# Layer 0 of a two-layer Flamingo block: scores at an earlier station, five score buffers, two value banks, and down-projection pieces at other stations

### Which function is being tuned?

```python
# layer 0, attention: 16 heads of 32
q = query @ Wq.T + bq;  k = key @ Wk.T + bk;  v = value @ Wv.T + bv      # heads split off
rel = einsum('bhqd,bhkd->bhqk', q, k) * scale
threshold = top_k(rel, int(K * 0.1))[0][..., -1:]
attn = softmax(where(rel < threshold, -inf, rel))
out = einsum('bhqk,bhkd->bhqd', attn, v) @ Wo.T + bo
# layer 0, MLP: one expert for each batch
y = gelu(tokens @ w1 + b1) @ w2 + b2                                     # 512 -> 2048 -> 512

x = x + tanh(g_xattn[0]) * attention0(layernorm(x), ctx, ctx)
x = x + tanh(g_ffn[0])   * mlp0(layernorm(x))
# layer 1 follows: another cross-attention and a ternary MLP, untouched here
```

### What was edited?

The scores of a step move from station k = 15 + step to k = 13 + step (LAG 1 to 3, FIRST 15 to 13), their top-12 search from 15 + step to 14 + step (TOPK_AT), and the exponential, the mask and all behind them stay where they were. The score buffers go from three to five. The value product of odd tiles goes to bT[1] (bV), so it waits for the normalisation of the tile before the last, no longer for the last one; in exchange the transposes of the second layer norm move from bT[1] to bT[0], which the attention output's transposes use too, and stand two stations later (r = 14, 18, 22, 26 for 12, 16, 20, 24), with new waits between the two uses. The down-projection pieces stand at r = 1, 2, 3, 4, 6, 7, 8, 10, 11, 12, 14, 15, 18, 20, 22, 24 (before: 1, 2, 3, 4, 5, 6, 8, 10, 11, 12, 14, 15, 16, 18, 19, 20), and a turn has 43 stations for 41. No arithmetic is added or taken away.

```diff
--- before.py
+++ after.py
@@ -36,13 +36,17 @@
 NM = F // P
 W2_LAG = 4
 
-LAG = 1
+AO_T, WO_AT, RES_AT, NORM_AT, XT_AT, XLOW_AT = 8, 9, 10, 11, 14, 15
+AO_BEFORE = [sum(4 * u + AO_T <= 4 * t + XT_AT for u in range(NT)) for t in range(NT)]
+X_BEFORE = [sum(4 * u + XT_AT < 4 * t + AO_T for u in range(NT)) for t in range(NT)]
+LAG = 3
 FIRST = NM - LAG
+TOPK_AT = FIRST + 1
 REAR = NM - 1
-STATIONS = REAR + STEPS + 10
-DOWN_AT = [REAR + n for n in (1, 2, 3, 4, 5, 6, 8, 10, 11, 12, 14, 15, 16, 18, 19, 20)]
+STATIONS = REAR + STEPS + XLOW_AT - 3
+DOWN_AT = [REAR + n for n in (1, 2, 3, 4, 6, 7, 8, 10, 11, 12, 14, 15, 18, 20, 22, 24)]
 MLP_AT = [[k] if k < NM else [NM + DOWN_AT.index(k)] if k in DOWN_AT else [] for k in range(STATIONS)]
-NSC = 3
+NSC = 5
 
 HD = 64
 R = 64
@@ -168,6 +172,7 @@
         bT = [pb("bT0"), pb("bT1")]
         bS, bP, bO, bY = pb("bS"), pb("bP"), pb("bO"), pb("bY")
         bQ = [bS, bY]
+        bV = [bO, bT[1]]
         bM = [pb("bM0"), pb("bM1")]
 
 
@@ -320,7 +325,7 @@
             def turn(b, c):
                 def x_high(n):
                     wait(act, xt_ps, b, n + 1)
-                    t, u = n % NT, (1 + n if n < NT else 1)
+                    t, u = n % NT, (1 + n if n < NT else 0)
                     xt = xta if n < NT else xtb
                     if n == NT and c is not None:
                         wait(act, h_ps, c, NM)
@@ -385,14 +390,14 @@
                         if i >= 2:
                             wait(act, o_ps, b, i - 1)
                         nc.scalar.activation(pt[i % 2][0:KEYS], four(bP[0:KEYS, :]), ACT.Copy).then_inc(pt_copy.sem, 1)
-                    if r % 4 == 0 and 0 <= (r - 8) // 4 < NT:
-                        t = (r - 8) // 4
+                    if (r - AO_T) % 4 == 0 and 0 <= (r - AO_T) // 4 < NT:
+                        t = (r - AO_T) // 4
                         wait(act, ao_ps, b, t + 1)
                         if t:
                             wait(act, y_ps, b, t)
                         nc.scalar.activation(aot[0][:], four(bT[0][:]), ACT.Copy).then_inc(ao_hi.sem, 1)
-                    if r % 4 == 1 and 0 <= (r - 13) // 4 < NT:
-                        x_high(NT + (r - 13) // 4)
+                    if (r - XLOW_AT) % 4 == 0 and 0 <= (r - XLOW_AT) // 4 < NT:
+                        x_high(NT + (r - XLOW_AT) // 4)
                     if k == STATIONS - 2:
                         wait(act, h_ps, b, 0)
                         w1_high(b, 0)
@@ -447,12 +452,15 @@
 
             def turn(b, c):
                 def x_transpose(n):
-                    u = 1 + n if n < NT else 1
+                    u = 1 + n if n < NT else 0
                     wait(pe, xn_done, b, n + 1)
-                    if u == 2:
+                    if n == 1:
                         wait(pe, cx_lo, b, 1)
-                    elif n >= 2:
-                        wait(pe, x_lo, b, n - 1 if n < NT else n)
+                    elif 2 <= n < NT:
+                        wait(pe, x_lo, b, n - 1)
+                    elif n >= NT:
+                        wait(pe, ao_lo, b, AO_BEFORE[n - NT])
+                        wait(pe, x_lo, b, n)
                     for k in range(NK):
                         ins = nc.tensor.transpose(bT[u % 2][:, k * P:(k + 1) * P], xn[n % 2][:, k * P:(k + 1) * P], ident[:])
                     ins.then_inc(xt_ps.sem, 1)
@@ -514,33 +522,32 @@
                         i = r - 3
                         t, g = i // NG, i % NG
                         wait(pe, pt_copy, b, i + 1)
-                        if g == 0 and t:
-                            wait(pe, o_norm, b, t)
+                        if g == 0 and t >= 2:
+                            wait(pe, o_norm, b, t - 1)
                         for j in range(HG):
                             col = (g * HG + j) * HD0
-                            ins = mm(bO[:, col:col + HD0], pt[i % 2][0:KEYS, j, :], v[0:KEYS, col:col + HD0],
+                            ins = mm(bV[t % 2][:, col:col + HD0], pt[i % 2][0:KEYS, j, :], v[0:KEYS, col:col + HD0],
                                      start=True, stop=True)
                         ins.then_inc(o_ps.sem, 1)
-                    if r % 4 == 0 and 0 <= (r - 8) // 4 < NT:
-                        t = (r - 8) // 4
+                    if (r - AO_T) % 4 == 0 and 0 <= (r - AO_T) // 4 < NT:
+                        t = (r - AO_T) // 4
                         wait(pe, o_norm, b, t + 1)
-                        if t == 0:
-                            wait(pe, x_lo, b, NT)
-                        else:
+                        wait(pe, x_lo, b, NT + X_BEFORE[t])
+                        if t:
                             wait(pe, ao_lo, b, t)
                         for k in range(NK):
                             ins = nc.tensor.transpose(bT[0][:, k * P:(k + 1) * P], ao[:, k * P:(k + 1) * P], ident[:])
                         ins.then_inc(ao_ps.sem, 1)
-                    if r % 4 == 1 and 0 <= (r - 9) // 4 < NT:
-                        t = (r - 9) // 4
+                    if (r - WO_AT) % 4 == 0 and 0 <= (r - WO_AT) // 4 < NT:
+                        t = (r - WO_AT) // 4
                         wait(pe, ao_lo, b, t + 1)
                         if t:
                             wait(pe, res1, b, t)
                         for k in range(NK):
                             product(bY[:], lambda h: aot[h][:, k, :], lambda h: wo[h][:, k, :], k, NK + 1)
                         mm(bY[:], upper[:], bow[:], start=False, stop=True).then_inc(y_ps.sem, 1)
-                    if r % 4 == 0 and 0 <= (r - 12) // 4 < NT:
-                        x_transpose(NT + (r - 12) // 4)
+                    if (r - XT_AT) % 4 == 0 and 0 <= (r - XT_AT) // 4 < NT:
+                        x_transpose(NT + (r - XT_AT) // 4)
 
                 def mlp(m):
                     if m < NM:
@@ -651,7 +658,7 @@
                         .then_inc(w1_lo.sem, 1)
 
                 def attention(k):
-                    s, r = k - FIRST, k - REAR
+                    r = k - REAR
                     if k == 0:
                         wait(dve, cx_hi, b, 1)
                         vec.tensor_tensor(cxt[1][:], four(bT[0][:, 0:NK * KEYS]), cxt[0][:], ALU.subtract).then_inc(cx_lo.sem, 1)
@@ -688,9 +695,10 @@
                             wait(dve, ao_ps, b, t)
                         else:
                             wait(dve, cxt_ps, b, 1)
-                        vec.tensor_tensor(ao[:].rearrange("p (h d) -> p h d", h=H), bO[:].rearrange("p (h d) -> p h d", h=H),
+                        vec.tensor_tensor(ao[:].rearrange("p (h d) -> p h d", h=H), bV[t % 2][:].rearrange("p (h d) -> p h d", h=H),
                                           rinv[:, t, :].unsqueeze(2).to_broadcast([P, H, HD0]), ALU.mult)\
                             .then_inc(o_norm.sem, 1)
+                    s = k - TOPK_AT
                     if 0 <= s < STEPS:
 
                         if s == 0:
@@ -720,12 +728,12 @@
                                                            top2[i % NSC][:, j, TOP - 9:TOP - 8], ex[i % 2][:, j, :],
                                                            ALU.is_ge, ALU.mult, accum_out=rsum[:, t, h:h + 1])
                         ins.then_inc(p_done.sem, 1)
-                    if r % 4 == 0 and 0 <= (r - 8) // 4 < NT:
-                        t = (r - 8) // 4
+                    if (r - AO_T) % 4 == 0 and 0 <= (r - AO_T) // 4 < NT:
+                        t = (r - AO_T) // 4
                         wait(dve, ao_hi, b, t + 1)
                         vec.tensor_tensor(aot[1][:], four(bT[0][:]), aot[0][:], ALU.subtract).then_inc(ao_lo.sem, 1)
-                    if r % 4 == 2 and 0 <= (r - 10) // 4 < NT:
-                        t = (r - 10) // 4
+                    if (r - RES_AT) % 4 == 0 and 0 <= (r - RES_AT) // 4 < NT:
+                        t = (r - RES_AT) // 4
                         wait(dve, y_ps, b, t + 1)
                         if t == 0 and c is not None:
                             dve.wait_ge(ld_r, c * 16 + 16)
@@ -733,11 +741,11 @@
                             .then_inc(res1.sem, 1)
                         wait(dve, res1, b, t + 1)
                         stats(NT + t, xr[:, t, :])
-                    if r % 4 == 3 and 0 <= (r - 11) // 4 < NT:
-                        t = (r - 11) // 4
+                    if (r - NORM_AT) % 4 == 0 and 0 <= (r - NORM_AT) // 4 < NT:
+                        t = (r - NORM_AT) // 4
                         normalise(NT + t, xr[:, t, :])
-                    if r % 4 == 1 and 0 <= (r - 13) // 4 < NT:
-                        x_low(NT + (r - 13) // 4)
+                    if (r - XLOW_AT) % 4 == 0 and 0 <= (r - XLOW_AT) // 4 < NT:
+                        x_low(NT + (r - XLOW_AT) // 4)
                     if k == STATIONS - 2:
                         w1_low(b, 0)
```

### Where does the old version spend its time?

How to read it: one execution, slowest core, us unless ns; L and a number is a source line. 1 busy time by engine, 2 the same in 40 slices (tenths; PEclk the granted TensorE clock), 3 DMA queues, 4 the chain that set the end, 5 groups by cost and what they waited for, 6 DMA issues and landing times. The chain is left out here.

```text
span 3311.4 us, 47624 instructions
## 1 busy us (share of the span) xinstructions
PE 2711.2 (82%) x15456; PEld 1505.6 (45%) x15456; DVE 1962.9 (59%) x5750; ACT 1333.0 (40%) x2643; POOL 380.7 (11%) x468
## 2 busy tenths in 40 slices
PE   3788888888888788889348888988879898887988
PEld 2544444453544444454125445463544546444463
DVE  4768575766857576674246555474655647465472
ACT  3454353635435363644253333333323334332332
POOL 1000000000000000000003021130312213031120
PEclk8698898989898898989659999999999999989999
DMA  2030211203031130303410000000000000000000
GB/s 73 1 118 14 92 53 58 87 10 122 14 100 45 59 86 32 104 10 121 151 55 1 16 14 17 13 1 17 13 17 13 17 1 13 17 13 17 13 1 13
DMA packets 66959, 135.03 MB, mean 41 GB/s; under 512 B 8137, under 2 KB 9161, under 8 KB 64688
## 3 DMA queue, kind: packets, MB, share of 16 engines
q1 hardware_dynamic: 62032, 123.23, 11.7%
q10 hardware_dynamic: 4224, 8.39, 0.7%
q0 software_dynamic: 480, 0.34, 0.1%
HBM read 106.77 MB, written 16.78 MB: 37 GB/s over the span
## 5 line engine op out<-in xcount | busy, mean ns | idle before, releaser
L441 PE MATMUL bM<-w2xl,hxh 128*128 128x512 f16 x512 | 217.1, 424 | 0.0
L440 PE MATMUL bM<-w2xh,hxh 128*128 128x512 f16 x512 | 216.8, 423 | 0.0
L442 PE MATMUL bM<-w2xh,hxl 128*128 128x512 f16 x512 | 215.5, 421 | 0.0
L299 POOL TENSOR_TENSOR rstd<-vare,half 128x1 f32<-128x1 f32 x64 | 42.5, 664 | 1454.7 <-DVE vare L627 1454.7
L369 ACT ACTIVATE sc<-bS 128x480 f32<-128x480 f32 x128 | 73.0, 570 | 299.1 <-PE bS L442 294.8
L521 PE MATMUL bO<-v,pt 120*128 120x32 f32 x1024 | 148.1, 292 | 47.8 <-DVE cx L691 47.8
L1271 ACT ACTIVATE l_qkth<-l_bT 128x512 f16<-128x512 f32 x128 | 76.5, 598 | 274.9 <-PE l_bT L1466 274.9
L521 PEld LDWEIGHTS bO<-v,pt 120*128 120x128 f32 x1024 | 147.2, 221 | 54.4 <-ACT pt L387 22.2
L702 DVE MAX8 top<-sc 128x8 f32<-128x120 f32 x512 | 107.2, 274 | 101.0 <-ACT sc L369 100.7
L1194 POOL TENSOR_TENSOR l_ex<-l_sc,l_smax 128x480 f32<-128x480 f32 x128 | 126.4, 987 | 334.4 <-DVE l_smax L1736 333.5
L379 ACT ACTIVATE ex<-sc,nb 128x120 f32<-128x120 f32 x512 | 160.4, 384 | 4.0
(11 more groups left out here) (412 smaller groups left out, 7643.9 us busy)
## 6 DMA issues: line engine op xcount, KB each, us to landing
w1r<-w SPq DMA_DIRECT2D x128, 256.0 KB, 2.7
w2r<-w SPq DMA_DIRECT2D x128, 256.0 KB, 2.6
xin<-x SPq DMA_DIRECT2D x8, 1024.0 KB, 5.8
xb<-xr SPq DMA_DIRECT2D x8, 1024.0 KB, 4.7
mid<-xb ACTq DMA_DIRECT2D x8, 1024.0 KB, 4.9
l_xin<-mid SPq DMA_DIRECT2D x8, 1024.0 KB, 6.0
out<-l_xo SPq DMA_DIRECT2D x8, 1024.0 KB, 4.2
l_xo<-L_ffn_w_fc SPq DMA_DIRECT2D x2, 1024.0 KB, 6.5
```

The costliest lines, as they stand in the source:

```text
L440: mm(out, lhs(0), rhs(0), start=(k == 0), stop=False)
L441: mm(out, lhs(0), rhs(1), start=False, stop=False)
L442: return mm(out, lhs(1), rhs(0), start=False, stop=(k == n - 1))
```

### How long did it take before?

| what | value |
|---|---|
| measured time, median (lowest to highest) | 3313.79 us (3300.41 to 3314.52) |
| the profiled execution: its own time, its span | 3313.26 us, 3311.4 us |
| busy over the span: TensorE, VectorE, ScalarE, GpSimd | 82%, 59%, 40%, 11% |
| first matmul of two full turns that follow each other | 753.22 us, 944.55 us (191.3 us a turn) |
| busy in a stretch of 190 us, 570 to 760 us: TensorE, VectorE, ScalarE | 161.4, 126.7, 89.2 us |

### What happened to the run time?

Faster: a run takes 3.9% less time than it did.

| | before | after |
|---|---|---|
| median (lowest to highest) | 3314.15 us (3300.41 to 3316.58) | 3180.16 us (3177.29 to 3186.49) |
| ratio, 95% interval | | 0.961 (0.958 to 0.964) |
| profiled execution, span | 3311.4 us | 3175.5 us |
| TensorE busy, granted clock over the span | 82%, 0.91 | 84%, 0.92 |

Of the 136 us between the two spans, 2.2 us lie ahead of the first turn, 8.2 us in the first turn (152.2 to 144.0 us), 101 us in the next six (1146.9 to 1045.9 us), 16.8 us in the last full turn and the MLP-only turn behind it, and 7.6 us in layer 1 (1712.9 to 1705.3 us).

What follows compares the result with a forecast made beforehand. Neither TensorE nor VectorE was taken as full; they stop each other in turn. Savings of 9 us in seven full turns (63), plus 3, less 7, made 59 us, so 3255 us, between 3215 and 3300.

Steps and rivals of the forecast that it cites:

- The idle time of the steps: Attention steps: early scores and a second value bank give back about 6 of TensorE's 13.5 us idle time.
- The clock: Attention steps: TensorE keeps its matmuls at whatever clock it gets, 0.87 in the profile; no gain counted.
- The end of the turn: Turn's end: pieces moved behind Wo cover the 3.26 us idle before the last transposes, gaining about 3 us.
- the 8.57 us: TensorE's idle time from the last transposes to the next turn's first matmul, no wait named; claimed to stay.
- The cost of the shared bank: Shared bank bT[0] and its new waits take back about 1 us a turn, 7 in all.
- the way to a slower kernel: Transposes wait for VectorE's low halves, pieces delay the last ones: about 3335 us; slower given 0.07.
- The first turn: The first turn, attention alone, gains perhaps 3 us.

### Why was the prediction wrong?

**The main cause.** The kernel is 134 us faster because TensorE, which a full turn runs on, lost 12.1 us of idle and half-clock time in the attention steps of a turn, and because 6.05 us of its work went into the end of the turn, where it costs nothing. A middle turn went from 191.2 to 174.1 us. In the turns compared the steps account for -19.35 us: 6.05 us are two down-projection pieces (5.6 us with their bias matmuls) and one tile's transposes that now stand behind the start of the last Wo product, 1.2 us two scores that now stand in the up-projection, 5.0 us less idle time, and 7.1 us the same work done in less busy time, at a granted clock of 0.94 for 0.89. The up-projection gives 2.4 us back, half of it the two scores; its clock is 0.97 for 1.00. No single part of the change does it: without the early scores the kernel took 3231.2 us, without the moved pieces 3228.7 us, with one value bank 3195.3 us, beside 3306.1 us for the kernel before on the same chip.

**The idle time of the steps: right in size.** The prediction had 6 us back of 13.5 us, and 5.0 us came back. Most of it goes with the early scores: with scores and search at one station again, and all else as in the kernel after, TensorE idled 13.0 us in the steps and waited 11.7 us a turn for masked exponentials, for 8.0 us after the change. That bears out the prediction's reason, that a search which no longer waits for scores hands them over sooner. It does not show in a plain comparison of before and after (7.2 and 8.0 us a turn), since the wait for the one value bank, 6.2 us a turn before, went at the same time. The second value bank by itself adds only 1.5 us a turn.

**The clock: the term that was missing.** The prediction wrote down the granted clock of 0.87 and took TensorE's matmuls "at whatever clock it gets", that is, with no term in the sum. This was the largest miss, 7.1 us in the steps of the turns compared. In the kernel before, the granted clock was at its lower level of 1.2 GHz for 37.5 us of a turn, and for 20.5 us after (medians of six turns). It fell there after TensorE had waited: behind a wait of 3.97 us for a masked exponential the matmuls of the next piece started 0.43 us apart for 3 us, for 0.21 to 0.22 us elsewhere. That the clock is a cause and not a companion was shown by adding work: with 47 useless matmuls in the waits of each full turn the kernel before got 1.5% faster (ratio 0.985, 0.982 to 0.987), with the clock of the steps at 0.97 and only 2.7 us more busy time for 10.1 us more work, so the clock gave back 7.5 us. The Trainium skill's page "Advanced Engine Details and Errata" says under "Clock Domains" that TensorE's array is gated to 1.2 GHz when idle; the 0.43 us behind the wait, twice the 0.21 us, agree.

**The end of the turn: gain right in kind, too small.** The prediction saw 3.26 us of idle time ahead of the last transposes and 8.57 us behind them, said that the second stays, and so counted about 3 us for two pieces that it took at 5.2 us and that take 5.6 us with their bias matmuls. The step that failed: the 8.57 us do not stay, they shrink when the last transposes start later. With 27 useless matmuls (5.8 us) ahead of the last transposes, the transposes stood 2.4 us later, the gap from them to the next turn's transposes of the context fell from 13.7 to 10.9 us, and the turn took 191.2 us as before. From the normalisation of the last tile to the same point it was 13.8 us in the kernel before and 13.2 us after, though 14.9 us with the pieces alone put back. So the whole 6.05 us of moved work was free, and about 0.6 us more came with it.

What holds the next turn shows in the traces, and no run tested it by itself. At the loop's wrap, where TensorE goes from the loop's end back to its start, the first up-projection matmul of the kernel before started 6.3 to 6.8 us after the last thing it waits for was written; at the one turn that stands behind the loop, 0.15 us. In 60 wraps of ten kernels the matmul behind the stop started 1.2 to 1.6 us after a 16 KB packet on the instruction queue had landed. So the wait that the profile could not name goes with the loading of instructions at the wrap. What decides when these packets are asked for stays open. The load of the next x is a small share: cut to 8 KB it left 12.5 us of the 13.8, and no gain in the kernel's time (ratio 1.000). The Trainium skill's page "Advanced Engine Details and Errata" gives about 51 ns for an unconditional branch under "Control Flow Timing". No row here shows the branch by itself; beside 6.3 us that figure would be a small part.

**The cost of the shared bank: not found.** The prediction took off 1 us a turn, and saw in this bank the way to a slower kernel. In after, TensorE's waits for bT[0] add up to less than 1 us in a turn's steps and end (0.2 us behind "issue"). With the pieces at their old stations, the last transposes did wait 3.50 us for VectorE's low half of the tile before, since no work stood ahead of them. About 0.6 us of that is the bank's doing: the tile that they transpose was itself ready only at 882.01 us, the low half at 882.61. The moved pieces cover both.

**The first turn: too small.** It has no MLP and gained 8.2 us, not 3. Half of that went back (144.0 to 148.6 us) when scores and search shared a station again. Beside full turns' 17 us this matters little.

**The parts overlap.** Moving the pieces alone made the kernel before 2.0% faster (1.5 to 2.5%), and all but the moved pieces 2.4% (2.1 to 2.7%); together they give 3.9%, not 4.4%. These intervals do not settle it, but the turns do: 10.4 us off a middle turn with either alone, 17.1 us with both. The clock is what they share: either alone raised it in the steps from 0.89 to 0.95 (with the pieces alone, in four of six turns). The idle time they do not share: with the pieces alone it stayed at 13.15 us, with the rest alone it fell to 9.1 us.

### What carries over to other kernels?

Where TensorE sets the time, count a wait twice: as idle time, and as the slower matmuls behind it, read from the starts of equal matmuls (0.43 for 0.22 us here). A cheap test is to put useless matmuls into the waits; if the kernel gets faster with more work, the clock has a price there. For idle time that ends with no wait named, do not call it fixed: add work ahead of it, as the 27 matmuls did, and see whether it shrinks. And look whether a packet of instructions lands just before it ends.

### What did the runs show of the hardware?

- More work made a kernel faster: 47 extra float16 matmuls a turn took 6.9 us off a turn of 191.2 us.
- The same idle time can cost differently. With only the pieces moved, TensorE idled 13.15 us in the steps, as before (13.5 us), but at a clock of 0.95 for 0.89 in four of six turns and 0.915 in two. One and the same wait of 2.96 us left the clock up in one turn and brought it down in the next, so the sum of the waits does not give the clock; what else does was not tested.
- At the loop's wrap 9.7 us went by in the kernel before from the start of the last transposes to the next turn's first matmul, and 3.3 us at the one such place where TensorE does not go back to the loop's start. A 1 MB load beside it accounted for 2.3 us (7.4 us with 8 KB), and for none of the kernel's time.
- In 60 wraps of ten kernels TensorE went on 1.2 to 1.6 us after a 16 KB packet of instructions had landed.
